# Four comparisons made one: wider VectorE instructions in the counting stage of a graph network kernel

## The chip, the cores and the metric

The kernel runs on one core of one Trainium2 chip. The metric is the device time of one execution in microseconds (us). The profiler's names stand for the engines: PE is TensorE's matmul and PEld its weight load, DVE is VectorE, ACT is ScalarE, POOL is GpSimd, SP is SyncE.

## What is computed

Four graph layers run over 12,500 nodes with 32 features and 400,000 edges sorted by destination; each layer is added to its input and normalized. Cut to what matters here:

```python
# layer 0: attention over the edges of each destination
h_src, h_dst = feat[src], feat[dst]
aij = (h_dst - h_src) @ (w2_W.T @ a_vec) + jnp.dot(a_vec, w2_b)
ss = h_src @ w2_W.T + w2_b
m = segment_max(aij, dst); aexp = jnp.exp(aij - m[dst])
alpha = aexp / segment_sum(aexp, dst)[dst]
out = segment_sum(alpha[:, None] * ss, dst) + feat @ w1_W.T + w1_b
# layer 1: three times the mean over the sources of each destination
for _ in range(3):
    x = segment_sum(x[src], dst) / denom
# layer 2: a small network on every edge, then segment_max
# layer 3: three times a normalized sum, norm[:, None] * x[src]
```

Layers 1 and 3 add up the same sources six times. The kernel therefore counts once, for blocks of edges of one destination, how often each node is a source, and keeps these counts as an 8-bit matrix in HBM. Layers 1 and 3 are then matmuls with that matrix.

## The kernel before

The program is a row of stages, each a block that all engines leave before the next begins: constants, slots and nodes, ends, `attend_and_count`, `finish_attention`, `propagate` (mean), `spread_nodes`, `judge_edges`, `finish_judging`, `propagate` (norm), output. The change lies in `attend_and_count`, which does two independent things side by side.

**Attention.** The edges are taken in 196 steps of 4 x 512. For each step POOL issues 16 indirect gathers (line 658), each of 128 table rows, whose row numbers it finds in the SBUF tile `ring`. The tile `rows` has two buffers: POOL may fill one while the other is packed. ACT packs the rows (line 789), PE transposes them into PSUM, and DVE runs `scan_scores` (a scan `peak`, three subtractions `args`, a copy) and, after ACT's exponentials, `scan_sums` (`value`, then the scans `den` and `num`). PE turns the sums back and ACT and SP put them out.

**Counting.** 490 sub-blocks of 32 tiles (`SUB` = 32) are each handled in four parts. ACT pairs two keys per tile, the high and the low part of the source's number (line 774). DVE's `compare` (line 723) makes one-hots of them: `hot_hi`, 98 wide, and `hot_lo`, 128 wide. PE multiplies the two (line 693), and ACT writes the sums as 8-bit numbers to `stage` (line 805), which SP stores. PE waits until both one-hots of a sub-block are whole (`hot` rises by one for each of the two), in either kernel.

The order of the work is written out by hand. A turn is 4 steps and 10 sub-blocks, shared as 2, 3, 2, 3; there are 49 turns. Within a step DVE runs all its `compare`s but the last, then `scan_scores`, the last `compare`, and `scan_sums`. So in a step of two, each `compare` is followed by one of the two scan parts. DVE's queue has no other work in this stage. POOL's queue holds nothing but the gathers; ahead of the 16 of a step it waits for `packed` and `listed` of the step two before. The matmuls, the stores and the loads are issued by other engines.

What the inputs of the DVE instructions are: the comparisons read the ramp and the paired keys, both in SBUF; `den` and `num` read two SBUF tiles; `args` reads `peak` and `neg`, both in SBUF, in its first subtraction (line 740); `peak`'s scan, the second subtraction and `value` have one input in PSUM.

Of the kernel before, what the change touches and what calls it, by code (L numbers as in the profile page):

```python
# [18 lines left out]
P = 128  # L19
# [4 lines left out]
SUB = 32  # L24
# [35 lines left out]
ALU = mybir.AluOpType  # L60
# [504 lines left out]
def attend_and_count(nc, sb, sem, pb, D, S):  # L565
# [38 lines left out]
    v = sem("attend_vector_step")  # L604
# [8 lines left out]
    hot = sem("matrix_one_hots_made")  # L613
# [2 lines left out]
    pair_stored = [sem(f"matrix_stage{w}_stored") for w in range(STAGES)]  # L616
    inject_zeroed = sem("spread_rows_zeroed")
    V = 3
    PIECE = SUB // 4
    TURNS = GROUP_CHUNKS // ATTEND_STEPS  # L620

    SHARE = [range(t * COUNT_SUBS // ATTEND_STEPS, (t + 1) * COUNT_SUBS // ATTEND_STEPS) for t in range(ATTEND_STEPS)]
# [3 lines left out]
    def step_of(i, t):  # L626

        return i * ATTEND_STEPS + t, t % 2, i * (ATTEND_STEPS // 2) + t // 2

    def sub_of(i, m):  # L630

        return i * COUNT_SUBS + m, m % 2, i * (COUNT_SUBS // 2) + m // 2
# [5 lines left out]
    def over_steps(eng, one):  # L638

        with eng.Fori(0, TURNS - 1) as i:  # L640
            for t in range(ATTEND_STEPS):
                one(i, t, False)
        for t in range(ATTEND_STEPS):
            one(TURNS - 1, t, t + 1 == ATTEND_STEPS)

    with nc.Block() as block:
        @block.gpsimd
        def _(pool):
            with pool.Fori(0, TURNS) as i:
                for t in range(ATTEND_STEPS):  # L650
                    _, u, n = step_of(i, t)
                    before = pool.snap(pool.to_reg(n))
                    pool.wait_ge(first_listed, 2)
                    pool.wait_ge(packed[u], before)
                    pool.wait_ge(listed[u], before)
                    for g in range(GROUPS):
                        for j in range(LANES):
                            nc.gpsimd.indirect_dma_start(out=rows[:, u, g, j, :], out_offset=None, in_=D.table0[:, :],  # L658
                                                         in_offset=rows_of(ring[:, u, g, j:j + 1])).then_inc(gathered[u], 16)
# [47 lines left out]
        @block.vector  # L707
        def _(dve):
            nc.vector.memset(zeros[:], 0.0)
            nc.vector.memset(peak[:, 0, 0:1], NEG)  # L710
            nc.vector.memset(num[:, 1, CHUNK - 1:CHUNK], 0.0)
            nc.vector.memset(den[:, 1, CHUNK - 1:CHUNK], 0.0).then_inc(begun, 1)
            dve.wait_ge(begun, 1)

            def compare(i, m):

                s, u, n = sub_of(i, m)
                dve.wait_ge(paired, s * 2 + 2)
                dve.wait_ge(counted[u], n * QUARTERS)
                for hots, ramp, two, width in ((hot_hi, S.ramp_hi, key2_hi, NH), (hot_lo, S.ramp_lo, key2_lo, P)):  # L720
                    for first in range(0, SUB, PIECE):
                        piece = slice(first, first + PIECE)
                        last = nc.vector.tensor_tensor(  # L723
                            hots[:, u, piece].rearrange("p v (h t) -> p v h t", t=2),
                            ramp[:].rearrange("p (h t) -> p h t", t=2).unsqueeze(1).to_broadcast([P, PIECE, width // 2, 2]),
                            two[:, u, piece].unsqueeze(2).to_broadcast([P, PIECE, width // 2, 2]), ALU.is_equal)
                    last.then_inc(hot, 1)

            def scan_scores(i, t):
                c, u, n = step_of(i, t)  # L730
                dve.wait_ge(v, c * V)
                dve.wait_ge(back[u], n)
                dve.wait_ge(flagged[u], n * 16 + 16)
                dve.wait_ge(turned[u], n + 1)

                nc.vector.tensor_tensor_scan(out=peak[:, u, 1:], data0=neg[:, u], data1=p_score[:],
                                             initial=peak[:, u, 0:1], op0=ALU.add, op1=ALU.max).then_inc(v, 1)
                dve.wait_ge(v, c * V + 1)

                nc.vector.tensor_tensor(args[:, u, 0], peak[:, u, 0:CHUNK], neg[:, u], ALU.add).then_inc(v, 1)  # L740
                nc.vector.tensor_tensor(args[:, u, 1], p_score[:], peak[:, u, 1:], ALU.subtract)
                dve.wait_ge(v, c * V + 2)
                nc.vector.tensor_tensor(args[:, u, 0], args[:, u, 0], peak[:, u, 1:], ALU.subtract).then_inc(exponents, 1)
                nc.vector.tensor_copy(peak[:, 1 - u, 0:1], peak[:, u, CHUNK:]).then_inc(v, 1)

            def scan_sums(i, t):
                c, u, n = step_of(i, t)
                dve.wait_ge(scanned, c * 2)
                dve.wait_ge(weighed, c + 1)
                nc.vector.tensor_tensor(value[:], weight[:, u, 1], p_val[:], ALU.mult).then_inc(used[u], 1)  # L750
                nc.vector.tensor_tensor_scan(out=den[:, u], data0=weight[:, u, 0], data1=weight[:, u, 1],
                                             initial=den[:, 1 - u, CHUNK - 1:], op0=ALU.mult, op1=ALU.add).then_inc(scanned, 1)
                dve.wait_ge(used[u], n + 1)
                nc.vector.tensor_tensor_scan(out=num[:, u], data0=weight[:, u, 0], data1=value[:],
                                             initial=num[:, 1 - u, CHUNK - 1:], op0=ALU.mult, op1=ALU.add).then_inc(scanned, 1)

            def one(i, t, is_last):
                for m in SHARE[t][:-1]:
                    compare(i, m)
                scan_scores(i, t)  # L760
                compare(i, SHARE[t][-1])
                scan_sums(i, t)

            over_steps(dve, one)
# [847 lines left out]
def graph_layers(nc, x, src, dst, attr, w1_W, w1_b, w2_W, w2_b, a, W1, b1, W2, b2, out, upto=99, only=None):  # L1612
# [22 lines left out]
    with ExitStack() as whole:  # L1635
# [44 lines left out]
        def matrix():  # L1680
            with ExitStack() as local:
                S.key_hi = keeper(local, nc.sbuf_tensor)("key_hi_all", [P, SLOTS + SUB], bf16)
                S.key_lo = keeper(local, nc.sbuf_tensor)("key_lo_all", [P, SLOTS + SUB], bf16)
                stage(prepare_slots_and_nodes)
                stage(prepare_ends)
                stage(attend_and_count)
            S.work = sb("work", [P, NH, FEAT], f32)
# [30 lines left out]
```

## Time and profile before

| what | value |
|---|---|
| median of 3 runs | 12,792.39 us (12,781.78 to 12,793.68) |
| the profiled execution's own time | 12,792.39 us |
| its span, first to last instruction | 12,790.7 us |
| mean granted TensorE clock | 0.728 |
| busy share: PE / DVE / ACT / POOL | 61% / 59% / 37% / 63% |
| `attend_and_count`, first to last gather's start | 346.7 to 4,798.8 us |

The page is read in this way. A group's row gives line, engine and operation, what is written and read with its shape, how often, then the busy time in us and the mean of one instruction in ns, and behind the second bar the idle time of the engine just before these instructions and who ended it. "issue" means that the profile shows nothing that the engine waited for. In a timeline row the first number is the start and the second how long it took; instructions of one kind in a row are merged, with their number as xN. Durations of neighbouring DVE instructions overlap a little in the records, as the next one is begun before the last one has drained.

### The profile page before, as it was taken

What the parts mean: (1) busy time and instruction counts of PE and PEld (TensorE: products, weight loads), DVE (VectorE), ACT (ScalarE), POOL (GpSimd) and SP (SyncE); (2) the same over time, 40 slices, a digit from 0 to 9 for tenths busy, and PEclk for the clock granted to TensorE, in tenths of its full rate; (3) what the DMA queues carried; (4) which work ended last, traced back from release to release, by engine and by line L of the source; (5) the groups of instructions that cost most, each with busy time, mean ns of one, the idle gap of its engine ahead of it and who ended that gap; (6) DMA issues with size and microseconds to landing.
All of it is one profiled execution on the core that took longest, in us unless ns stands there. A gap on an engine that the chain in (4) does not pass through costs nothing. (4 is left out here: it accounts for less than half of the span.)

```text
span 12790.7 us, 255586 instructions
## 1 busy us (share of the span) xinstructions
PE 7790.9 (61%) x99382; PEld 6461.1 (51%) x99382; DVE 7539.1 (59%) x10807; ACT 4788.1 (37%) x7104; POOL 8007.7 (63%) x7325
## 2 busy tenths in 40 slices
PE   2555555555555553999992444444444444499998
PEld 2455555555555553999891111111111111498998
DVE  4677777777777775777772333333333333677777
ACT  1445554545454543656560000000000000365655
POOL 6777777777777773324246777777777777342423
PEclk7555555555555556999996777777777777799999
DMA  5233333333233334989892222222222222598988
GB/s 97 84 99 96 97 98 95 97 96 100 93 100 96 97 93 160 366 333 367 330 367 43 65 65 65 65 65 65 65 66 66 66 65 58 209 368 332 372 332 306
DMA packets 940769, 1950.86 MB, mean 153 GB/s; under 512 B 315486, under 2 KB 538548, under 8 KB 940332
## 3 DMA queue, kind: packets, MB, share of 16 engines
q1 hardware_dynamic: 587723, 1664.30, 35.3%
q0 software_dynamic: 235776, 185.47, 8.9%
q10 hardware_dynamic: 117216, 100.45, 2.7%
q8 instruction: 26, 0.43, 0.0%
q14 instruction: 28, 0.22, 0.0%
HBM read 1571.46 MB, written 381.38 MB: 153 GB/s over the span
## 5 line engine op out<-in xcount | busy, mean ns | idle before, releaser
L658 POOL DMA_INDIRECT attend_and_count_rows<-table,attend_and_count_ring x3136 | 3442.3, 1098 | 1083.2 <-issue 1011.1
L1357 POOL DMA_INDIRECT judge_edges_src_rows<-table,judge_edges_ring x3136 | 2983.6, 951 | 965.5 <-issue 942.3
L1206 POOL DMA_INDIRECT base<-slot_sums,last_slot x588 | 1075.3, 1829 | 2440.0 <-DMA slot_sums<-propagate_mean_whole 1126.2
L693 PE MATMUL attend_and_count_counts<-attend_and_count_hot_hi,attend_and_count_hot_lo 128*128 128x98 bf16 x15680 | 1384.6, 267 | 1904.9 <-DVE attend_and_count_hot_lo L723 992.8
L693 PEld LDWEIGHTS attend_and_count_counts<-attend_and_count_hot_hi,attend_and_count_hot_lo 128*128 128x128 bf16 x15680 | 1166.4, 131 | 2122.0 <-DVE attend_and_count_hot_lo L723 1045.5
L1417 PE MATMUL judge_edges_p_hid<-judge_edges_attr_feat,judge_edges_w 128*128 128x512 f32 x784 | 614.6, 877 | 2293.3 <-DVE judge_edges_src_feat L1460 2293.3
L1112 PE MATMUL propagate_norm_p_dense<-propagate_norm_split,propagate_norm_part 128*128 128x96 bf16 x36456 | 1620.2, 207 | 234.0 <-ACT propagate_norm_part L1019 171.2
L1112 PE MATMUL propagate_mean_p_dense<-propagate_mean_split,propagate_mean_part 128*128 128x96 bf16 x36456 | 1620.2, 207 | 226.1 <-ACT propagate_mean_part L1019 170.7
L1112 PEld LDWEIGHTS propagate_norm_p_dense<-propagate_norm_split,propagate_norm_part 128*128 128x128 f16 x36456 | 1604.5, 99 | 235.8 <-ACT propagate_norm_part L1019 172.0
L1112 PEld LDWEIGHTS propagate_mean_p_dense<-propagate_mean_split,propagate_mean_part 128*128 128x128 f16 x36456 | 1604.5, 99 | 227.1 <-ACT propagate_mean_part L1019 170.8
L805 ACT CAST attend_and_count_stage<-attend_and_count_counts 128x784 uint8<-128x784 f32 x1960 | 1485.2, 812 | 340.6 <-PE attend_and_count_counts L693 334.3
L1417 PEld LDWEIGHTS judge_edges_p_hid<-judge_edges_attr_feat,judge_edges_w 128*128 128x128 f32 x784 | 193.8, 278 | 2595.1 <-issue 2595.1
L723 DVE TENSOR_TENSOR attend_and_count_hot_hi<-ramp_hi,attend_and_count_key_hi 128x784 bf16<-128x784 bf16 x1960 | 976.7, 559 | 758.5 <-ACT attend_and_count_key_lo L774 758.5
L1460 DVE STREAM_TRANSPOSE judge_edges_src_feat<-judge_edges_src_rows 128x512 f32<-128x512 f32 x196 | 202.9, 1035 | 2055.3 <-DMA judge_edges_src_rows<-table,judge_edges_ring 2055.3
L723 DVE TENSOR_TENSOR attend_and_count_hot_lo<-ramp_lo,attend_and_count_key_lo 128x1024 bf16<-128x1024 bf16 x1960 | 1231.8, 688 | 0.0
L1019 ACT CAST propagate_norm_part<-propagate_norm_raw 128x1536 uint16<-128x1536 uint8 x744 | 1057.5, 1472 | 102.5 <-ACT propagate_norm_whole L1070 61.9
L1019 ACT CAST propagate_mean_part<-propagate_mean_raw 128x1536 uint16<-128x1536 uint8 x744 | 1057.5, 1472 | 101.3 <-ACT propagate_mean_whole L1070 61.8
L1494 ACT ACTIVATE judge_edges_hidden<-judge_edges_p_hid,judge_edges_b 128x512 f32<-128x512 f32 x392 | 247.8, 683 | 1727.3 <-PE judge_edges_p_hid L1417 1727.3
L1487 ACT COPY judge_edges_ring<-src_all 128x16 int32 (+1 forms) x196 | 39.7, 204 | 2079.3 <-DMA judge_edges_src_rows<-table,judge_edges_ring 1938.0
L789 ACT COPY attend_and_count_pack<-attend_and_count_rows 128x512 f32<-128x512 f32 x392 | 222.8, 615 | 1201.9 <-DMA attend_and_count_rows<-table,attend_and_count_ring 1201.9
L1456 DVE TENSOR_TENSOR_SCAN judge_edges_dst_feat<-judge_edges_keep,judge_edges_dst_feat,judge_edges_firsts 128x512 f32<-128x512 bf16 x196 | 252.1, 1286 | 631.3 <-DMA judge_edges_neg<-neg_flags 627.5
L1417 PE MATMUL judge_edges_p_hid<-judge_edges_dst_feat,judge_edges_w 128*128 128x512 f32 x784 | 566.1, 815 | 0.0
(264 smaller groups left out, 12022.3 us busy)
## 6 DMA issues: line engine op xcount, KB each, us to landing
propagate_mean_raw<-matrix SPq DMA_DIRECT2D x372, 1568.0 KB, 8.7
propagate_norm_raw<-matrix SPq DMA_DIRECT2D x372, 1568.0 KB, 8.6
matrix<-attend_and_count_stage SPq DMA_DIRECT2D x245, 784.0 KB, 3.6
scan<-attend_and_count_out SPq DMA_DIRECT2D x196, 272.0 KB, 2.5
inject<-attend_and_count_zeros SPq DMA_DIRECT2D x49, 1024.0 KB, 4.6
attend_and_count_rows<-table,attend_and_count_ring POOLq DMA_INDIRECT x3136
judge_edges_src_rows<-table,judge_edges_ring POOLq DMA_INDIRECT x3136, 2.5
judge_edges_dst_rows<-inject SPq DMA_DIRECT2D x195, 256.0 KB
```

Source lines behind the costliest of these rows:

```text
L658: nc.gpsimd.indirect_dma_start(out=rows[:, u, g, j, :], out_offset=None, in_=D.table0[:, :], in_offset=rows_of(ring[:, u, g, j:j + 1])).th ...
L693: last = nc.tensor.matmul(counts[:, r % 2, k // 4, NH * (k % 4):NH * (k % 4) + NH], hot_lo[:, u, slot, :], hot_hi[:, u, slot, :], start=Tr ...
L723: last = nc.vector.tensor_tensor(hots[:, u, piece].rearrange("p v (h t) -> p v h t", t=2), ramp[:].rearrange("p (h t) -> p h t", t=2).unsq ...
L789: last = nc.scalar.copy(pack[:, u, :, w].rearrange("p j g f -> p g j f"), rows[:, u, :, :, FEAT * w:FEAT * (w + 1)])
L805: nc.scalar.copy(stage[:, w, :, at:at + SLOTS_Q].rearrange("p h (b v) -> p h b v", b=2), counts[:, r % 2, :, 0:4 * NH].rearrange("p b (v h ...
L1019: last = nc.scalar.copy(counts_as_bits(u % 2, side)[:, s], raw[:, u, s, side.start * PAIR:side.stop * PAIR].rearrange("p (h w t) -> p h t ...
L1112: last = nc.tensor.matmul(p_dense[:, u, 0:3 * FEAT], part[:, u % 2, h].rearrange("p t w -> p (t w)").bitcast(f16), split[:, h].rearrange(" ...
L1206: nc.gpsimd.indirect_dma_start(out=sums[:, h, :], out_offset=None, in_=D.slot_sums[0:blocks * BLOCK, :], in_offset=rows_of(S.last_slot[:, ...
L1357: nc.gpsimd.indirect_dma_start(out=src_rows[:, u, lane, :], out_offset=None, in_=D.table2[:, :], in_offset=rows_of(ring[:, u, lane:lane + ...
L1417: last = nc.tensor.matmul(p_hid[:, u % 2, half], w1[:, part, half], feat[:, u % 2], start=(part == 2), stop=(part == 0))
L1456: nc.vector.tensor_tensor_scan(out=dst_feat[:, u % 2], data0=keep[:, u], data1=firsts[:], initial=dst_feat[:, 1 - u % 2, CHUNK - 1:], op0= ...
L1494: last = nc.scalar.activation(hidden[:, u % 2, half], p_hid[:, u % 2, half], ACT.Relu, bias=b1[:, half:half + 1])
```

## The change

The loop that splits each comparison into four pieces of 8 tiles is taken out, and each one-hot of a sub-block is made by one instruction over its 32 tiles. Tiles, buffers, semaphores, the order of the two one-hots and all other engines' code stay as they are.

```diff
-    PIECE = SUB // 4
...
                 for hots, ramp, two, width in ((hot_hi, S.ramp_hi, key2_hi, NH), (hot_lo, S.ramp_lo, key2_lo, P)):
-                    for first in range(0, SUB, PIECE):
-                        piece = slice(first, first + PIECE)
-                        last = nc.vector.tensor_tensor(
-                            hots[:, u, piece].rearrange("p v (h t) -> p v h t", t=2),
-                            ramp[:].rearrange("p (h t) -> p h t", t=2).unsqueeze(1).to_broadcast([P, PIECE, width // 2, 2]),
-                            two[:, u, piece].unsqueeze(2).to_broadcast([P, PIECE, width // 2, 2]), ALU.is_equal)
-                    last.then_inc(hot, 1)
+                    nc.vector.tensor_tensor(
+                        hots[:, u].rearrange("p v (h t) -> p v h t", t=2),
+                        ramp[:].rearrange("p (h t) -> p h t", t=2).unsqueeze(1).to_broadcast([P, SUB, width // 2, 2]),
+                        two[:, u].unsqueeze(2).to_broadcast([P, SUB, width // 2, 2]), ALU.is_equal).then_inc(hot, 1)
```

## Rows read from the trace of the kernel before

**Rows 1.** The page: the gathers of two stages, and ACT's wait for them
```profile
L658 POOL DMA_INDIRECT attend_and_count_rows<-table,attend_and_count_ring x3136 | 3442.3, 1098 | 1083.2 <-issue 1011.1
L1357 POOL DMA_INDIRECT judge_edges_src_rows<-table,judge_edges_ring x3136 | 2983.6, 951 | 965.5 <-issue 942.3
...
L789 ACT COPY attend_and_count_pack<-attend_and_count_rows 128x512 f32<-128x512 f32 x392 | 222.8, 615 | 1201.9 <-DMA attend_and_count_rows<-table,attend_and_count_ring 1201.9
```

**Rows 2.** GpSimd's waits over the whole span: total us, times, longest
```profile
POOL attend_and_count_rows L658 <- issue: 1011.1, 3135, 3.9
...
POOL attend_and_count_rows L658 <- ACT attend_and_count_ring L823: 72.1, 1, 72.1
```

**Rows 3.** All gathers of line 658: duration ns min/median/max, first and last start
```profile
L658 POOL DMA_INDIRECT attend_and_count_rows<-table,attend_and_count_ring x3136: 940/944/4064, 346.7 to 4798.8; - x196
```

**Rows 4.** One stretch: busy us (instructions) of PE, PEld, DVE, ACT, POOL; clock, DMA, GB/s
```profile
2500.00:2900.00 400.00, 232.70 (x1910) 213.53 (x1911) 302.08 (x494) 199.46 (x374) 309.20 (x283) 0.57 0.31 96
```

**Rows 5.** GpSimd in order of time, one step of the stage (start, us)
```profile
2502.69 0.95 POOL L658 DMA_INDIRECT attend_and_count_rows<-table,attend_and_count_ring  x1 [0.30 <-issue]
2503.95 1.95 POOL L658 DMA_INDIRECT attend_and_count_rows<-table,attend_and_count_ring  x1 [0.30 <-issue]
...
2515.17 0.95 POOL L658 DMA_INDIRECT attend_and_count_rows<-table,attend_and_count_ring  x1 [0.30 <-issue]
...
2517.68 1.21 POOL L658 DMA_INDIRECT attend_and_count_rows<-table,attend_and_count_ring  x1 [0.30 <-issue]
...
2523.12 1.37 POOL L658 DMA_INDIRECT attend_and_count_rows<-table,attend_and_count_ring  x1 [0.30 <-issue]
```

**Rows 6.** VectorE in order of time, the same step
```profile
2503.89 1.25 DVE L754 TENSOR_TENSOR_SCAN attend_and_count_num<-attend_and_count_weight,attend_and_count_num,attend_and_count_value 128x512 f32<-128x512 f32 x1
2505.81 2.00 DVE L723 TENSOR_TENSOR attend_and_count_hot_hi<-ramp_hi,attend_and_count_key_hi 128x784 bf16<-128x784 bf16 x4 [0.67 <-ACT attend_and_count_key_lo L774]
2507.72 2.53 DVE L723 TENSOR_TENSOR attend_and_count_hot_lo<-ramp_lo,attend_and_count_key_lo 128x1024 bf16<-128x1024 bf16 x4
2514.32 1.28 DVE L736 TENSOR_TENSOR_SCAN attend_and_count_peak<-attend_and_count_neg,attend_and_count_peak,attend_and_count_p_score 128x512 f32<-128x512 bf16 x1 [4.07 <-PE attend_and_count_p_score L670]
...
2517.51 1.99 DVE L723 TENSOR_TENSOR attend_and_count_hot_hi<-ramp_hi,attend_and_count_key_hi 128x784 bf16<-128x784 bf16 x4
2519.42 2.53 DVE L723 TENSOR_TENSOR attend_and_count_hot_lo<-ramp_lo,attend_and_count_key_lo 128x1024 bf16<-128x1024 bf16 x4
...
2522.47 1.27 DVE L751 TENSOR_TENSOR_SCAN attend_and_count_den<-attend_and_count_weight,attend_and_count_den 128x512 f32<-128x512 f32 x1
```

**Rows 7.** Line 723's comparisons: duration ns min/median/max
```profile
L723 DVE TENSOR_TENSOR attend_and_count_hot_hi<-ramp_hi,attend_and_count_key_hi x1960: 530/559/640, 369.6 to 4823.3; 128x784 bf16<-128x784 bf16 x196
L723 DVE TENSOR_TENSOR attend_and_count_hot_lo<-ramp_lo,attend_and_count_key_lo x1960: 673/684/740, 371.5 to 4825.6; 128x1024 bf16<-128x1024 bf16 x196
```

**Rows 8.** Both engines in a later stage with long VectorE instructions
```profile
10867.98 3.42 DVE L1581 TENSOR_TENSOR finish_judging_part<-finish_judging_cut,finish_judging_both 128x3136 f32<-128x3136 f32 x1
10868.62 3.61 POOL L1565 DMA_INDIRECT finish_judging_best_node<-scan,last_edge  x1 [0.30 <-issue]
...
10872.83 3.43 DVE L1581 TENSOR_TENSOR finish_judging_more<-finish_judging_cut,finish_judging_both 128x3136 f32<-128x3136 f32 x1
10873.78 3.30 POOL L1565 DMA_INDIRECT finish_judging_best_node<-scan,last_edge  x1 [0.30 <-issue]
10876.30 3.43 DVE L1583 TENSOR_TENSOR finish_judging_part<-finish_judging_part,finish_judging_more 128x3136 f32<-128x3136 f32 x1
10877.38 3.15 POOL L1565 DMA_INDIRECT finish_judging_best_node<-scan,last_edge  x1 [0.31 <-issue]
```

**Rows 9.** GpSimd's longest kind of gather, and VectorE beside it
```profile
2548.64 1.97 DVE L723 TENSOR_TENSOR attend_and_count_hot_hi<-ramp_hi,attend_and_count_key_hi 128x784 bf16<-128x784 bf16 x4
...
2549.77 4.06 POOL L658 DMA_INDIRECT attend_and_count_rows<-table,attend_and_count_ring  x1 [0.30 <-issue]
...
2550.53 2.48 DVE L723 TENSOR_TENSOR attend_and_count_hot_lo<-ramp_lo,attend_and_count_key_lo 128x1024 bf16<-128x1024 bf16 x4
```

## The prediction

> **What bounds the kernel now.** I read the page first, for the stage and the gathers. The stages follow one another, so what counts is what paces `attend_and_count`. DVE is busy there for 302 of 400 us and POOL for 309 [rows 4], and by these shares neither is full. The waits decide. POOL sat idle between its 3,136 gathers for 1,011.1 us, every time for "issue", some 0.30 us a time [rows 2, 5]; it waited for another engine once, ahead of the first gather. From the first gather's start to the last's 4,798.8 - 346.7 = 4,452 us pass [rows 3], and 3,442.3 busy + 1,011.1 idle = 4,453 [rows 1, 2]. So the stage is POOL's queue from end to end. The other side of it: ACT stood still for 1,201.9 us waiting for gathered rows, 6.1 us in each of 196 steps [rows 1]. That is the slack of ACT, PE and DVE behind POOL. A step takes 4,452 / 196 = 22.7 us, which is sixteen times 1.42.
>
> Next I asked why a gather takes 1,098 ns here, but 951 in `judge_edges` [rows 1], with a median of 944 in the stage itself [rows 3]. The mean lies above the median through some long ones: (3,442.3 - 3,136 x 0.944) / 196 = 481.9 / 196 = 2.46 us a step. In order of time the long ones lie on certain DVE instructions. A gather at 2503.95 began 0.06 us into `num` and took 1.95, 1.01 over; it was let go 1.07 us into `num`. One at 2523.12 began 0.65 us into `den` and took 1.37, 0.43 over, so let go at 1.08. One at 2517.68 was 0.17 us into the first piece of a `hot_hi` and was 0.27 over, which ends at 0.44, when that piece gives way to the next. One at 2515.17 ran inside `peak`'s scan of 1.28 us and took 0.95, nothing over [rows 5, 6]. `num`, `den` and the comparisons read two SBUF tiles; `peak`'s scan has an input in PSUM. So a gather that is started under a DVE instruction with two SBUF inputs waits till that instruction is about done, be it long or short.
>
> **The change, part by part.** *Fewer instructions.* From medians, 240 elements more cost 684 - 559 = 125 ns, 0.521 ns each, and 151 ns are fixed [rows 7]. An instruction of 3,136 elements should show 1.785 us and one of 4,096 elements 2.285 us. Neighbours overlap by 0.08 us: four pieces last 2.00 us, not 4 x 0.559 = 2.236 [rows 6, 7]. So from start to start `hot_hi` goes from 4 x 0.478 = 1.91 (2505.81 to 2507.72 [rows 6]) to 1.70 us, `hot_lo` from 4 x 0.604 = 2.42 to 2.20. A `compare` takes 3.90 us, not 4.33, and 490 of them save DVE some 210 us. All of that is hidden: POOL covers it, and ACT's 6.1 us a step were there before. Were POOL's pace gone, up to these 210 us would show. PE's start is the same in either kernel, since it always waited for both whole one-hots, and DVE hands them over 0.4 us earlier.
>
> *Longer blocks for POOL.* This is the part on the path. An unhindered gather starts 0.944 + 0.305 = 1.25 us after the one before. Before, a gather caught in a comparison waited for the rest of one piece, at most 0.44 us in `hot_hi`. Now it waits for the rest of the whole instruction. By rows 5 and 6 the block ends some 0.04 us ahead of the next start, so 1.66 us into the new `hot_hi` and 2.16 us into the new `hot_lo`.
> - `hot_hi`: it is longer than 1.25 us, so one gather always starts in it, at a point between 0 and 1.25 us. It waits between 1.66 and 0.41 us, in the middle 1.04. Where it falls is set by landings and ACT's queue, and I take it as even.
> - `hot_lo`: the next gather starts 1.25 us after that one is let go, which is 1.66 + 1.25 - 1.70 = 1.21 us into `hot_lo`, and it waits 2.16 - 1.21 = 0.95 us.
>
> No comparison of this length is in the stage, but the trace has the case elsewhere, with two-input instructions of 3.42 us. A gather begun 0.64 us into one took 3.61 us, 2.67 over, which ends 3.31 us into it. Where two such instructions follow each other, one gather is let through between them, and the next, begun 1.08 us into the second, takes 3.15 us [rows 8]. That is just the pattern assumed above.
> - The scans: after a `compare` that stands ahead of `scan_sums`, the next gather comes 1.21 us after `hot_lo`'s end, 0.6 us into `den` (`value` lies between, has a PSUM input and takes some 0.6), and waits 0.47. The one after it is at 1.13 us in `num`, past the 1.07 at which the block ended. The first `args` subtraction adds about 0.56 / 1.25 x 0.28 = 0.13.
>
> The sum per step: 2.5 compares x (1.04 + 0.95) + 0.47 + 0.13 = 5.58 us, against 2.46 now. That is 3.12 us x 196 = +611 us, all on POOL's queue and so on the path. Bounds: every first gather let off lightly gives 2.5 x (0.41 + 0.95) + 0.60 = 4.00, +302 us; each caught at the very start gives 2.5 x (1.66 + 0.95) + 0.60 = 7.13, +915 us. The profiled execution's time is the median itself, 12,792 (span 12,790.7 and 1.7 around it), so 13,403; I say 13,400.
>
> *A rule against it.* The Trainium skill, "SBUF — State Buffer", section "Who interferes with whom", says that a DVE instruction with two SBUF inputs contends with a GpSimd instruction that reads SBUF, and that the shared pair is held for the whole instruction. The same section lets `tensor_tensor` not stall DMAs, on the inference that descriptor generation needs only the write interface. By the first rule the sum is the +611 above, by the second it is 0. The trace sides with the first: 2.67 us over under a `tensor_tensor` [rows 8].
>
> **The rivals.**
> - *No change.* The gathers' waits have another cause than the comparisons (their rows in HBM, the queue), or a block is cut off however long the instruction. Then POOL still paces and the 210 us of DVE stay hidden: 12,792. For it speaks that half of the gathers show no wait at all; against it, that the one begun under `peak`'s scan has none while those under two-SBUF-input instructions do [rows 5, 6], and the long ones [rows 8]. Chance 0.05. The second rule of the skill's page would make it so.
> - *Faster.* A gather is let in at points within a long instruction, as it is between pieces now, so that what it loses goes with the time that DVE holds two inputs. That time falls from 4.33 to 3.90 us per compare, by a tenth. The comparisons' share of the loss is at most (2.46 - 0.60) / 2.5 = 0.74 us per compare, so 0.074 x 490 = 36 us come back: 12,756. It decides if a merged `compare` costs POOL under 0.74 us in all. Against it: the 1.01 us in `num` and the 2.67 us in rows 8 were single waits through one instruction. Chance 0.04.
> - *POOL is not let in between the two.* The gather at 2549.77 took 4.06 us and ended only with the last piece of `hot_lo`; it was passed over at several ends of pieces [rows 9]. If every gather caught in `hot_hi` waited to `hot_lo`'s end, a compare would cost 1.04 + 2.20 = 3.24 us, a step 8.7, and the whole 6.24 x 196 = +1,223: 14,015. Against it: the median of 944 [rows 3] and the case where one got through between two long ones [rows 8]. Chance 0.05.
> - The change doing nothing at all is excluded, as the split is plain in the count of 1,960 each.
>
> **How the numbers follow.** The main case has 0.85, its time 13,400, its range 13,090 to 13,710 from the two bounds. Since it holds over 8 in 10 by itself, that is the range given. What this kernel's measurement can tell from no change is about 0.2%, 26 us. Slower: 0.85 + 0.05 + 0.01 for smaller losses = 0.91; same 0.05; faster 0.04.
>
> **What would show it.** 490 comparisons of each kind, near 1.785 and 2.285 us. The gathers' median still 0.944, but their mean from 1.098 to (2,960 + 5.58 x 196) / 3,136 = 1.29 us, with a maximum for single blocks near 2.6 in `hot_hi`. The idle time before them still "issue", some 1,011 us. First to last gather about 5,063 us. DVE's busy time some 210 us less, and ACT's wait for gathered rows longer by about as much as the stage. All later stages unchanged. The prediction is wrong if gathers under a merged comparison stay below 1.4 us, if POOL begins to wait for `packed`, or if the points at which gathers fall into `hot_hi` bunch at one end.

## The result and the profile after

| | us |
|---|---|
| before | 12,793.03, median of 4 runs (12,781.78 to 12,799.42) |
| changed | 13,236.4, median of 4 runs (13,234.04 to 13,245.45) |
| ratio changed / before | 1.0347, 95% interval 1.0333 to 1.0362 |

The change makes the kernel 443 us slower. The forecast was 13,400, with a range of 13,090 to 13,710.

The first profile of the changed kernel has a span of 14,030 us, some 790 more than its timed runs. Its gathers in the counting stage are those of the clean profile below, but in `judge_edges` POOL also waited 568 us for ACT, and that stage was long. These are its rows of the page for the gathers of the two stages:

```profile
L657 POOL DMA_INDIRECT attend_and_count_rows<-table,attend_and_count_ring x3136 | 3921.7, 1251 | 1073.4 <-issue 1001.7
L1353 POOL DMA_INDIRECT judge_edges_src_rows<-table,judge_edges_ring x3136 | 3029.0, 966 | 1535.5 <-issue 955.9
```

The same kernel was run once more at the end (13,252.78, median of 4, ratio 1.0381, 1.0363 to 1.0398, against 12,766.3 on that chip), with a profile whose `judge_edges` is as before. All rows of the changed kernel from here on are of that profile. The page, in answer to [rows 1]:

```profile
L657 POOL DMA_INDIRECT attend_and_count_rows<-table,attend_and_count_ring x3136 | 3920.6, 1250 | 1074.3 <-issue 1002.8
L1353 POOL DMA_INDIRECT judge_edges_src_rows<-table,judge_edges_ring x3136 | 2976.3, 949 | 965.2 <-issue 941.5
```

GpSimd's waits, and all gathers of the stage (duration min/median/max, first and last start), in answer to [rows 2] and [rows 3]:

```profile
POOL attend_and_count_rows L657 <- issue: 1002.8, 3135, 2.1
```

```profile
L657 POOL DMA_INDIRECT attend_and_count_rows<-table,attend_and_count_ring x3136: 938/945/2507, 351.0 to 5273.5; - x196
```

The stage is POOL's queue as before: 3,920.6 busy + 1,002.8 idle = 4,923 us, and from the first gather's start to the last's 5,273.5 - 351.0 = 4,922.5 us pass, 470 more than the 4,452 before. The idle time is still all "issue". `judge_edges`' gathers are where they were, 949 ns against 951. So the whole loss is in the length of the gathers, 1,250 ns against 1,098, while their median is still 945.

One stretch of 400 us, in answer to [rows 4], and the comparisons, in answer to [rows 7]:

```profile
2500.00:2900.00 400.00, 204.03 (x1726) 186.58 (x1727) 255.72 (x206) 180.18 (x339) 318.90 (x256) 0.59 0.30 87
```

```profile
L720 DVE TENSOR_TENSOR attend_and_count_hot_hi<-ramp_hi,attend_and_count_key_hi x490: 1778/1791/1850, 374.0 to 5294.9; 128x3136 bf16<-128x3136 bf16 x164
L720 DVE TENSOR_TENSOR attend_and_count_hot_lo<-ramp_lo,attend_and_count_key_lo x490: 2277/2284/2287, 375.7 to 5296.6; 128x4096 bf16<-128x4096 bf16 x164
```

DVE is busy for 256 of 400 us, before it was 302. ACT's wait for gathered rows grew from 1,201.9 to 1,716.2 us, by 514, so that ACT, PE and DVE stand further behind POOL than before. The comparisons last 1.79 and 2.28 us, as forecast (1.785 and 2.285). In order of time, in answer to [rows 5] and [rows 6], POOL and DVE together through one `compare` and the scans:

```profile
2499.44 1.78 DVE L720 TENSOR_TENSOR attend_and_count_hot_hi<-ramp_hi,attend_and_count_key_hi 128x3136 bf16<-128x3136 bf16 x1
...
2500.63 1.41 POOL L657 DMA_INDIRECT attend_and_count_rows<-table,attend_and_count_ring  x1 [0.30 <-issue]
2501.14 2.29 DVE L720 TENSOR_TENSOR attend_and_count_hot_lo<-ramp_lo,attend_and_count_key_lo 128x4096 bf16<-128x4096 bf16 x1
2502.34 1.90 POOL L657 DMA_INDIRECT attend_and_count_rows<-table,attend_and_count_ring  x1 [0.30 <-issue]
...
2503.94 1.28 DVE L747 TENSOR_TENSOR_SCAN attend_and_count_den<-attend_and_count_weight,attend_and_count_den 128x512 f32<-128x512 f32 x1
2504.54 1.42 POOL L657 DMA_INDIRECT attend_and_count_rows<-table,attend_and_count_ring  x1 [0.30 <-issue]
```

A gather that starts 1.19 us into `hot_hi` takes 1.41, 0.47 over. The next starts 1.20 us into `hot_lo` and takes 1.90, 0.96 over. The third starts 0.60 us into `den` and is 0.48 over. In another `compare` the first gather falls earlier into `hot_hi`, at 0.53 us, and is 1.14 over:

```profile
2526.34 1.78 DVE L720 TENSOR_TENSOR attend_and_count_hot_hi<-ramp_hi,attend_and_count_key_hi 128x3136 bf16<-128x3136 bf16 x1
...
2526.87 2.08 POOL L657 DMA_INDIRECT attend_and_count_rows<-table,attend_and_count_ring  x1 [0.30 <-issue]
```

### The profile page after: what moved, and what is told of

It reads as the page before. It is cut to its first block and busy times, and to the rows that moved or that the text cites. A ratio compares the mean times of both kernels' runs of the same rounds, so it can differ in the third digit from the quotient of the medians.

```text
span 14030.5 us, 252646 instructions
## 1 busy us (share of the span) xinstructions
PE 7954.3 (57%) x99382; PEld 6496.0 (46%) x99382; DVE 7349.7 (52%) x7867; ACT 4832.8 (34%) x7104; POOL 8433.5 (60%) x7325
## 5 line engine op out<-in xcount | busy, mean ns | idle before, releaser
L657 POOL DMA_INDIRECT attend_and_count_rows<-table,attend_and_count_ring x3136 | 3921.7, 1251 | 1073.4 <-issue 1001.7
L692 PE MATMUL attend_and_count_counts<-attend_and_count_hot_hi,attend_and_count_hot_lo 128*128 128x98 bf16 x15680 | 1434.1, 269 | 2323.8 <-ACT attend_and_count_stage L801 1399.5
L1202 POOL DMA_INDIRECT base<-slot_sums,last_slot x588 | 976.0, 1660 | 2668.1 <-DMA slot_sums<-propagate_mean_whole 1236.7
L801 ACT CAST attend_and_count_stage<-attend_and_count_counts 128x784 uint8<-128x784 f32 x1960 | 1533.5, 812 | 917.6 <-PE attend_and_count_counts L692 507.3
L1413 PE MATMUL judge_edges_p_hid<-judge_edges_attr_feat,judge_edges_w 128*128 128x512 f32 x784 | 560.1, 804 | 1808.9 <-issue 1017.5
L1463 DVE TENSOR_TENSOR_SCAN judge_edges_best<-judge_edges_neg,judge_edges_best,judge_edges_p_msg 128x512 f32<-128x512 bf16 x196 | 246.6, 1258 | 2480.4 <-remote 1945.5
L720 DVE TENSOR_TENSOR attend_and_count_hot_hi<-ramp_hi,attend_and_count_key_hi 128x3136 bf16<-128x3136 bf16 x490 | 878.7, 1793 | 1140.3 <-issue 616.5
L1422 PE MATMUL judge_edges_p_msg<-judge_edges_hidden,judge_edges_w 128*128 128x512 f32 x784 | 527.8, 810 | 1060.9 <-ACT judge_edges_hidden L1490 617.0
L720 DVE TENSOR_TENSOR attend_and_count_hot_lo<-ramp_lo,attend_and_count_key_lo 128x4096 bf16<-128x4096 bf16 x490 | 1119.2, 2284 | 0.0
L1422 PEld LDWEIGHTS judge_edges_p_msg<-judge_edges_hidden,judge_edges_w 128*128 128x128 f32 x784 | 183.7, 248 | 1327.8 <-issue 816.3
```

The costliest lines, as they stand in the source:

```text
L692: last = nc.tensor.matmul(counts[:, r % 2, k // 4, NH * (k % 4):NH * (k % 4) + NH], hot_lo[:, u, slot, :], hot_hi[:, u, slot, :], start=Tr ...
L720: nc.vector.tensor_tensor(hots[:, u].rearrange("p v (h t) -> p v h t", t=2), ramp[:].rearrange("p (h t) -> p h t", t=2).unsqueeze(1).to_br ...
L801: nc.scalar.copy(stage[:, w, :, at:at + SLOTS_Q].rearrange("p h (b v) -> p h b v", b=2), counts[:, r % 2, :, 0:4 * NH].rearrange("p b (v h ...
L1202: nc.gpsimd.indirect_dma_start(out=sums[:, h, :], out_offset=None, in_=D.slot_sums[0:blocks * BLOCK, :], in_offset=rows_of(S.last_slot[:, ...
L1413: last = nc.tensor.matmul(p_hid[:, u % 2, half], w1[:, part, half], feat[:, u % 2], start=(part == 2), stop=(part == 0))
L1422: last = nc.tensor.matmul(p_msg[:, u % 2], w2[:, half], hidden[:, u % 2, half], start=(half == 0), stop=(half == HALVES - 1))
```

## Experiments

Theory A: a gather that starts while DVE runs an instruction with two SBUF inputs waits for the rest of that instruction, and POOL paces the stage. Rival B: the loss comes from DVE's own chain or the hand-over of the one-hots. "Stage" below is the time from the first gather's start to the last's. "Over" is (POOL's busy time for the gathers - 3,136 x 0.944) / 196, the waits in us a step; it is 2.46 in the kernel before and (3,920.6 - 2,960.4) / 196 = 4.90 in the changed one. The rows are all gathers of the stage (duration ns min/median/max, first and last start). The median of the kernel before on the same chip was 12,771.02 for the first four experiments, 12,775.05 for the next four, 12,766.47 for the last three.

**One part of the change at a time.** Only `hot_hi` whole, or only `hot_lo`:

```diff
-                for hots, ramp, two, width in ((hot_hi, S.ramp_hi, key2_hi, NH), (hot_lo, S.ramp_lo, key2_lo, P)):
+                for hots, ramp, two, width, PIECE in ((hot_hi, S.ramp_hi, key2_hi, NH, SUB), (hot_lo, S.ramp_lo, key2_lo, P, SUB // 4)):
```

> Only hot_hi is one instruction; hot_lo stays in four pieces. Theory A (a gather started under a comparison waits for the rest of that instruction): hot_hi costs POOL what it costs in the changed kernel, about 0.76 us per compare; the next gather starts 1.21 us into hot_lo, right at the seam of its second and third piece (2 x 0.604 us), and waits either nothing or 0.55 us. That is 0.8 to 1.3 us per compare against 0.74 before, so 0 to +270 us, about 12,920 us. Rival B (the loss comes from the hand-over to PE or from DVE's own chain, not from POOL): DVE is freed of 0.2 us per compare, so no change or up to 100 us faster, 12,690 to 12,790.

```profile
L657 POOL DMA_INDIRECT attend_and_count_rows<-table,attend_and_count_ring x3136: 940/944/2557, 346.1 to 4915.7; - x196
```

Measured: 12,897.06, ratio 1.0099 (1.0082 to 1.0116), +126 us. Stage 4,569.6 us, over (3,572.0 - 2,960.4) / 196 = 3.12. Only A gives the sign, and the time is near the middle of its range; B is out. The middle is in part luck: in the trace the gathers that begin under the whole `hot_hi` wait 1.08 us per compare, not 0.76, and none waits under the pieces of `hot_lo`, where 0 or 0.55 had been expected.

The other way round, `SUB // 4` for `hot_hi` and `SUB` for `hot_lo`:

> Only hot_lo is one instruction; hot_hi stays in four pieces. Theory A: the gathers leave hot_hi at a seam of its pieces and meet hot_lo at 0.26, 0.74 or 1.21 us, so they wait 1.9, 1.4 or 0.95 us of its 2.16 us block, with some 0.3 us in hot_hi before: about 1.6 us per compare against 0.74, +410 us, about 13,200 us (13,050 to 13,350): nearly the whole loss of the change. Rival B: no change or up to 100 us faster, 12,690 to 12,790.

```profile
L657 POOL DMA_INDIRECT attend_and_count_rows<-table,attend_and_count_ring x3136: 940/945/2860, 345.6 to 5293.1; - x196
```

Measured: 13,272.36, ratio 1.0391 (1.0373 to 1.0408), +501 us. Stage 4,947.5 us, over 5.03. The loss from `hot_lo` alone is a little more than that of the whole change. The two parts don't add up (126 + 501 against 443 to 486), and by A they should not: a whole `hot_hi` lets its gather go at its own end, so that the next meets `hot_lo` at 1.20 us and waits 0.96. With pieces in `hot_hi` the gathers come to `hot_lo` earlier, at 0.25, 0.73 or 1.21 us (251, 155 and 81 of them), as expected, and wait longer, up to 1.92 (the longest gather took 2.86).

**Other numbers of pieces.** Two, and in the experiment after it eight (`SUB // 8`):

```diff
-    PIECE = SUB // 4
+    PIECE = SUB // 2
```

> Each comparison in two pieces of 16 tiles. Theory A: blocks of 0.84 us in hot_hi and 1.09 us in hot_lo, about 1.1 us lost per compare against 0.74, +170 us, 12,960 us (12,880 to 13,080). If POOL's loss went with the whole time of DVE's comparisons and not with the length of one, it would fall by 3 per cent: 12,780. Rival B: 12,660 to 12,790, as DVE is freed of 0.28 us per compare.

```profile
L658 POOL DMA_INDIRECT attend_and_count_rows<-table,attend_and_count_ring x3136: 940/945/1976, 347.5 to 5026.3; - x196
```

Measured: 13,017.39, ratio 1.0187 (1.017 to 1.0204), +246 us; stage 4,678.8, over 3.67. The sign is A's, the size 1.4 times what A gave.

> Each comparison in eight pieces of 4 tiles (0.27 and 0.34 us from start to start). Theory A: a gather waits for the rest of a short piece, about 0.13 us, three or four times in a compare, 0.4 us per compare against 0.74; -170 us, 12,620 us (12,540 to 12,740): faster than both kernels. DVE's extra 0.55 us per compare lies in the 6.1 us a step for which ACT waits for rows. Rival B, or a loss that goes with DVE's whole time: slower than before, up to +270 us, 12,800 to 13,060.

```profile
L658 POOL DMA_INDIRECT attend_and_count_rows<-table,attend_and_count_ring x3136: 940/947/4603, 350.3 to 5255.1; - x196
```

Measured: 13,252.65, ratio 1.0378 (1.0351 to 1.0404), +482 us, the opposite of what A said. Over is (3,901.6 - 2,960.4) / 196 = 4.80, and the longest gather took 4.6 us. A wait for the rest of a piece of 0.3 us can't be that long. In order of time, DVE and POOL of that kernel:

```profile
2512.47 2.27 DVE L723 TENSOR_TENSOR attend_and_count_hot_hi<-ramp_hi,attend_and_count_key_hi 128x392 bf16<-128x392 bf16 x8 [7.71 <-ACT attend_and_count_key_lo L774]
...
2514.65 2.77 DVE L723 TENSOR_TENSOR attend_and_count_hot_lo<-ramp_lo,attend_and_count_key_lo 128x512 bf16<-128x512 bf16 x8
2514.77 3.47 POOL L658 DMA_INDIRECT attend_and_count_rows<-table,attend_and_count_ring  x1 [0.30 <-issue]
```

The gather starts 0.12 us into the first piece of `hot_lo` and takes 3.47 us, 2.53 over. The eight pieces end at 2514.65 + 2.77 = 2517.42, and the gather ends 0.82 us later. A gather let go at the end of a comparison needs just that: the one at 2502.34 above ends at 2504.24, 0.81 us after `hot_lo`'s end. So this one was passed over at all seven seams. Counted over the stage, 257 gathers are over by more than 2 us, by 713 us in sum, 3.64 us a step; what is left, 1.17 us a step, is what A allows for short pieces (0.4 x 2.5 and the scans' 0.6 at most). The kernel before has 36 such gathers with 112 us, of which [rows 9] show one, the changed kernel has none. All 36 and all 257 got in at the end of the last piece of `hot_lo`, and none at a seam before it. This gave theory C: at the seam of two instructions with two SBUF inputs a waiting gather may be passed over, and it then stays out till DVE comes to an instruction of another kind, or to none.

**POOL's pace taken away.** Half of the gathers of each step are left out (the rows of two quarters of the edges are zeros), in the kernel before and in the changed one:

```diff
-                    for g in range(GROUPS):
+                    for g in range(GROUPS - 2):
...
-                act.wait_ge(gathered[u], n * (16 * EACH) + 16 * EACH)
+                act.wait_ge(gathered[u], n * (16 * 8) + 16 * 8)
```

> The kernel before with 8 of the 16 gathers of a step left out (the rows of the third and fourth quarter are zeros, so the attention of half the edges is left out). It takes POOL's pace away: eight gathers and their waits make some 12.5 us a step, under the 22.7 - 6.1 = 16.6 us that ACT, PE and DVE needed behind POOL. Theory A: the stage falls to 16.6 to 18 us a step, 11,600 to 11,900 us. It is the base for the next run.

> The same 8 gathers left out of the changed kernel. Theory A (the loss comes only through POOL's pace): with POOL no longer the pace the loss is gone, and DVE's 0.43 us per compare show in part: equal to the run with half the gathers of the kernel before, or up to 210 us faster. Rival B (the loss comes from the hand-over of whole one-hots or DVE's own chain): some 440 us slower than that run, as in the full kernels.

All gathers of the one kernel and of the other, and POOL's longest wait for another engine in each (total us, times, longest):

```profile
L659 POOL DMA_INDIRECT attend_and_count_rows<-table,attend_and_count_ring x1568: 940/1246/5243, 349.7 to 3993.2; - x196
```

```profile
POOL attend_and_count_rows L659 <- ACT attend_and_count_ring L795: 683.5, 192, 10.4
```

```profile
L658 POOL DMA_INDIRECT attend_and_count_rows<-table,attend_and_count_ring x1568: 938/1388/4832, 351.3 to 3910.2; - x196
```

```profile
POOL attend_and_count_rows L658 <- ACT attend_and_count_ring L791: 643.8, 187, 6.4
```

Measured: 12,004.0 (0.939, 0.9375 to 0.9406) and 11,896.81 (0.931, 0.9294 to 0.9325). With the gathers halved the change makes the kernel 107 us faster. POOL waits for ACT in nearly every step, 684 and 644 us, while ACT waits for gathered rows once in the one kernel and twice in the other (12.0 and 14.9 us in all). So the gathers, long as they are (medians 1.25 and 1.39 us), no longer pace the stage. The loss exists only where POOL paces; what the fewer instructions give shows where it does not, half of the 210 us of DVE. The first kernel came out above its range (11,600 to 11,900): the stage takes 3,643.5 / 196 = 18.6 us a step, where the slack behind POOL had let me expect 16.6 to 18.

The second kernel shows besides that whole comparisons don't keep a gather from being passed over. Its longest gather took 4.83 us, 3.89 over, while the longest comparison lasts 2.28. Another of these:

```profile
435.03 1.26 DVE L752 TENSOR_TENSOR_SCAN attend_and_count_num<-attend_and_count_weight,attend_and_count_num,attend_and_count_value 128x512 f32<-128x512 f32 x1
436.17 4.82 POOL L658 DMA_INDIRECT attend_and_count_rows<-table,attend_and_count_ring  x1 [0.30 <-issue]
436.20 1.76 DVE L722 TENSOR_TENSOR attend_and_count_hot_hi<-ramp_hi,attend_and_count_key_hi 128x3136 bf16<-128x3136 bf16 x1
437.89 2.28 DVE L722 TENSOR_TENSOR attend_and_count_hot_lo<-ramp_lo,attend_and_count_key_lo 128x4096 bf16<-128x4096 bf16 x1
```

It began at the end of `num`, 0.03 us ahead of `hot_hi`, and got in only at the end of `hot_lo`, 3.88 us over. 89 gathers of this kernel do that, 97 others that began at the same place did not wait at all, and 7 that began in `hot_hi` were passed over at its end. In the kernel before with half the gathers 287 of 1,568 were passed over. In the full changed kernel 195 gathers begin at that place in `num`, but the next comparison follows 5 us later or more.

**No inputs.** The changed kernel with a fill in place of each comparison; the one-hots, and with them the counts, are left out.

```diff
-                    nc.vector.tensor_tensor(
-                        hots[:, u].rearrange("p v (h t) -> p v h t", t=2),
...
+                    nc.vector.memset(hots[:, u], 0.0).then_inc(hot, 1)
```

> The changed kernel with each comparison replaced by a fill of zeros of the same tile, an instruction without inputs (the one-hots and so the counts are left out). Theory A (a gather waits for an instruction with two SBUF inputs): no waits under the fills, however long; only den's and args' remain, 0.6 us a step against 2.46; about -365 us against the kernel before, 12,400 us. If it is any long DVE instruction that holds POOL, the gathers' mean stays above 1.1 us.

```profile
L657 POOL DMA_INDIRECT attend_and_count_rows<-table,attend_and_count_ring x3136: 939/945/1551, 348.8 to 4399.6; - x196
```

The fills, from the groups of DVE in the first 3,650 us of the stage:

```profile
L720 DVE MEMSET attend_and_count_hot_lo<- 128x2048 uint32 x438 | 773.1, 1765 | 164.5 <-issue 164.5
L720 DVE MEMSET attend_and_count_hot_hi<- 128x1568 uint32 x438 | 597.9, 1365 | 700.0 <-ACT attend_and_count_key_lo L767 628.3 <-issue 63.5 <-ACT attend_and_count_key_hi L767 8.2
```

Measured: 12,376.14, ratio 0.9686 (0.967 to 0.9702), -399 us. The fills last 1.37 and 1.77 us each, longer than any piece before, and hold nobody: the gathers' mean is 961 ns and over is (3,013.6 - 2,960.4) / 196 = 0.27. A little less was left than expected, 0.27 against 0.6, and 399 us were gained against 365. What counts is not the length alone. (Whether the fill is quicker than the comparison does not matter here, as POOL paces.)

That it is the two SBUF inputs, the kernel before shows in two instructions of one operation, shape and length. The first `args` (line 740) reads two SBUF tiles, the second (line 741) one in SBUF and one in PSUM. One gather begins 0.18 us into the first, another 0.18 us into the second:

```profile
2466.89 0.69 DVE L740 TENSOR_TENSOR attend_and_count_args<-attend_and_count_peak,attend_and_count_neg 128x512 f32<-128x512 f32 x1
2467.07 1.33 POOL L658 DMA_INDIRECT attend_and_count_rows<-table,attend_and_count_ring  x1 [0.30 <-issue]
...
2516.25 0.68 DVE L741 TENSOR_TENSOR attend_and_count_args<-attend_and_count_p_score,attend_and_count_peak 128x512 f32<-128x512 f32 x1
2516.43 0.95 POOL L658 DMA_INDIRECT attend_and_count_rows<-table,attend_and_count_ring  x1 [0.30 <-issue]
```

The first is 0.39 us over, the second not at all. Of the gathers that begin between 0.03 and 0.5 us into the one or the other, 46 of 46 wait under line 740 and none of 48 under line 741.

**Seams.** A one-element fill behind each piece:

```diff
                             two[:, u, piece].unsqueeze(2).to_broadcast([P, PIECE, width // 2, 2]), ALU.is_equal)
-                    last.then_inc(hot, 1)
+                        at = first // PIECE + (SUB // PIECE if width == P else 0)
+                        if first + PIECE == SUB:
+                            last.then_inc(hot, 1)
+                        mark = nc.vector.memset(tick[:, at:at + 1], 0.0)
+                mark.then_inc(ticked, 1)
```

`ticked` is waited for ahead of the next `compare`, so that the fills of a column stay in order.

> The kernel before with a one-element fill (no input) behind each of the four pieces. Theory C, made after the run with eight pieces: at a seam between two two-input instructions a waiting gather is sometimes passed over, and then stays out until an instruction of another kind comes; a fill at each seam lets it in. In the kernel before 36 gathers were over by more than 2 us, 112 us in sum, and that should go: -60 to -110 us, about 12,690 us, the longest gather under 2 us. Theory A alone, with no passing over: no change, and slower if DVE's 0.5 us more per compare counted.

```profile
L660 POOL DMA_INDIRECT attend_and_count_rows<-table,attend_and_count_ring x3136: 938/946/1425, 350.4 to 4646.2; - x196
```

Measured: 12,634.66, ratio 0.9887 (0.9871 to 0.9904), -140 us. No gather takes over 1.43 us, over is 1.60. POOL's busy time fell by 168 us, more than the 112 us of long waits. The rest is at `num`: the waits of gathers that begin under it were 77 us in the kernel before and are 0.1 us here. Before, 73 gathers began on average 0.057 us into `num` and waited 1.0 us each; here 92 begin on average 0.048 us into it and none waits. So a shift of the gathers by some 10 ns was worth about 70 us.

The same with eight pieces:

> Eight pieces per comparison, each followed by a one-element fill. With eight pieces alone 257 gathers were over by more than 2 us, 713 us in sum, and all others together by 228 us, 1.2 us a step. Theory C: the fills let every waiting gather in at the next seam, the 713 us go, and the stage falls by some 650 us against eight pieces alone: 12,550 to 12,620 us, as long as DVE (some 21 us of a step by then) does not become the pace; if it does, 12,650 to 12,800. If passing over has nothing to do with the kind of the next instruction: 13,250, as with eight pieces.

```profile
L660 POOL DMA_INDIRECT attend_and_count_rows<-table,attend_and_count_ring x3136: 938/966/1829, 350.7 to 4628.2; - x196
```

Measured: 12,613.62, ratio 0.988 (0.9863 to 0.9896), -153 us, and 639 less than eight pieces alone. Over falls from 4.80 to 1.46. It does not reach the 1.17 counted above.

The changed kernel's whole comparisons, each with a fill (`PIECE = SUB`):

> The changed kernel with a one-element fill behind each whole comparison. In the changed kernel no gather was passed over; its loss is the length of the blocks. Theory C: no gain, 13,200 to 13,260 us. If the fills of the four-piece kernel had helped in another way than by letting gathers in at seams, this one would gain as well, 140 us: 13,100.

```profile
L660 POOL DMA_INDIRECT attend_and_count_rows<-table,attend_and_count_ring x3136: 938/945/2557, 350.6 to 5264.3; - x196
```

Measured: 13,243.42, ratio 1.0374 (1.0356 to 1.0391). As expected, nothing: its waits are the blocks themselves.

Four pieces, with fills only behind the last piece of `hot_hi` and the last of `hot_lo`:

```diff
-                        mark = nc.vector.memset(tick[:, at:at + 1], 0.0)
+                        if first + PIECE == SUB:
+                            mark = nc.vector.memset(tick[:, at:at + 1], 0.0)
```

> Four pieces, with fills only behind the last piece of hot_hi and the last of hot_lo. Theory C: a gather passed over in hot_hi gets in at the fill behind it, at most 1.9 us and not 4.1 after it came; the 112 us of long waits shrink to some 40, while a gather passed over within hot_lo is helped by nothing: 12,700 us, between the kernel before and the one with eight fills a compare (12,635).

```profile
L660 POOL DMA_INDIRECT attend_and_count_rows<-table,attend_and_count_ring x3136: 938/944/1924, 349.0 to 4636.4; - x196
```

Measured: 12,616.79, ratio 0.9881 (0.9864 to 0.9897), -150 us. It is as fast as eight fills a compare, where I had expected half their gain. POOL's busy time fell by 177 us: the 112 us of long waits are gone, and those at `num` fell from 77 to 1, which the expectation did not count. The longest gather, of 1.92 us, waited for `num`. Just one was passed over, in `hot_hi`:

```profile
4491.08 1.97 DVE L727 TENSOR_TENSOR attend_and_count_hot_hi<-ramp_hi,attend_and_count_key_hi 128x784 bf16<-128x784 bf16 x4
4492.21 1.65 POOL L660 DMA_INDIRECT attend_and_count_rows<-table,attend_and_count_ring  x1 [0.30 <-issue]
```

It was 0.71 over, so let go at 4492.92, at the end of `hot_hi` where the fill stands. The 36 of the kernel before, begun at the same place, waited to the end of `hot_lo`.

That gather is what C expects, but it is one. For the rest, the runs with fills don't separate two causes. Either a fill lets a waiting gather in, or the fills only move the places at which gathers begin, as they did at `num`. All 36 of the kernel before began 0.19 to 0.20 us into the third piece of `hot_hi`, where 40 gathers begin in all; with eight fills two begin there, with two fills three. In the kernel with eight pieces 228 of the 257 began 0.10 to 0.12 us into one of the last four pieces of `hot_hi` or the first of `hot_lo`, where 483 gathers begin; with its fills none does. That the long waits go with the fills is measured; that the fills end them at the seam is argued.

Together with the eight pieces and their fills it is the fastest version found, 1.2% under the kernel before, for two one-element instructions more in a `compare`.

The last run was the changed kernel again, whose profile stands at the top:

> The changed kernel once more, for a profile in which the stages behind the counting stage are as long as before. In the first profile of it the counting stage grew by 469 us, but the span by 1,240, of which judge_edges and its neighbours had 770 us that the timed runs do not have. Every theory expects 13,220 to 13,250 us here; a counting stage of some 4,900 us from the first gather's start to the last's, with a mean gather of 1.24 to 1.25 us, and all later stages within some 10 us of the kernel before. If judge_edges is long again, the change reaches beyond its stage.

Measured: 13,252.78, as said, 3 us above what was expected, with a stage of 4,922.5 us and a mean gather of 1,250 ns, as expected. `judge_edges` is as long as before, so its length in the first profile was not the change's; what caused it stays open.

## Why the prediction was right, point by point

*What bounds.* POOL's queue paces the stage in all kernels but those with half the gathers, in which the same change gains 107 us. This step held.

*Fewer instructions.* 1.79 and 2.28 us, against 1.785 and 2.285 forecast; from `hot_hi`'s start to `hot_lo`'s 2501.14 - 2499.44 = 1.70 us, as forecast. The DVE time freed was hidden, as said.

*Longer blocks.* The block ends 1.66 to 1.67 us into `hot_hi` (1.19 + 0.47, 0.53 + 1.14) and 2.16 us into `hot_lo` (1.20 + 0.96), where 1.66 and 2.16 were worked out from the pieces. `hot_lo`'s term, 0.95 us per compare, measured 0.96 in these rows and 0.95 over the stage, `den`'s 0.47 measured 0.48. The term for `args` counts its first instruction alone (in the code an addition). The third reads two SBUF tiles as well, but in neither kernel does a gather begin inside it, so that it adds nothing; 0.12 were measured for 0.13.

*The step that missed* is the size of the term for `hot_hi`, "in the middle 1.04", taken from places spread evenly over 1.25 us. It made the point forecast +611 us where 443 and 486 were measured. In the turn from 2499 to 2588 us the ten waits under `hot_hi` are 0.47, 0.78, 0.45, 1.14, 0.62, 0.47, 0.80, 0.61, 1.14 and 0.75 us, mean 0.72. The places bunch late, at 0.52 to 1.25 us. Over the whole stage 459 of the 535 gathers that begin under `hot_hi` begin 0.5 us into it or later, and their waits are 0.78 us per compare. The gathers are not random against DVE: the block at the end of one `compare` sets them in step with DVE, and they come to the next `hot_hi` at a few fixed places. In a `compare` right behind `args` it is 0.53 or 1.19 us. Some fall just at the start of `hot_hi` and pass. The prediction named this bunching as what could make it wrong; it came, and the time stayed in the range only because the range allowed for every place. With the stage's 0.78 and 0.95 per compare, 2.5 x (0.78 + 0.95) + 0.48 + 0.12 is 4.9 us a step, and 4.90 were measured, where 5.58 were forecast. (4.90 - 2.46) x 196 = 478 us, against 470 in the stage and 443 and 486 in the two sets of timed runs.

*The rivals.* No change: excluded by the rows and by the fills in place of comparisons. The Trainium skill, "SBUF — State Buffer", section "Who interferes with whom", infers that `tensor_tensor` doesn't stall DMAs because descriptor generation needs the write interface only; here the gathers waited 0.96 us under each whole `hot_lo`. Its other rule, that DVE instructions with two SBUF inputs contend with GpSimd's reads and the loser waits for the whole instruction, agrees with the waits here, 1.90 us for a gather begun 1.20 us into `hot_lo`, but for those of the gathers that were passed over, which waited for more than one. Faster: the time for which DVE holds two inputs fell by a tenth, and the loss doubled. POOL kept out through both comparisons: not in the changed kernel, where no gather was over by more than 1.56 us. The mechanism is real all the same. With eight pieces it costs 3.6 us a step, and with whole comparisons and half the gathers 96 of 1,568 were kept out. The prediction set it aside because rows 8 show a gather let in between two long instructions; that this also held for every gather of the changed kernel was in part luck, as it depends on where the gathers happen to begin.

*What stays open.* When a waiting gather is passed over. In the kernel before it came to those that started some 0.2 us into the third piece of `hot_hi`, in the one with eight pieces mostly to those 0.10 to 0.12 us into a piece, and in the one with whole comparisons and half the gathers to those just ahead of `hot_hi`, while others at the same places got in at the next end or did not wait. Whether a fill opens the seam or moves the gathers is open as well. Which of POOL's accesses waits was not tried either.

## What to carry to other kernels

Where POOL's gathers pace a stage, look at what DVE runs beside them, and not at its busy time: an instruction with two SBUF inputs holds a gather up until it ends, so its length is the price, and it goes up as instructions are merged for their fixed cost. Merging is right where POOL has slack, as the kernels with half the gathers show. Long series of short two-input instructions are no cure in themselves. Look at the longest gather, not only at the median: if it took longer than the longest instruction beside it can explain, gathers are passed over, and a one-element fill of 0.06 us between the instructions is worth a try. Here it gave 140 to 153 us against the kernel before.

## What was not expected of the hardware

A gather can be passed over at the seam of two back-to-back two-input instructions: up to 4.6 us for one that takes 0.94 alone, 257 times in 3,136 with pieces of 0.27 and 0.34 us, 36 times with pieces of 0.48 and 0.60. With whole comparisons it never happened in the full kernel, but 96 times in 1,568 with half the gathers, up to 4.8 us. With one-element fills in all the seams it was not seen (longest gather 1.43 us with four pieces, 1.83 with eight), though gathers then also began at other places. And the finest split is not limited by DVE yet: with eight pieces and sixteen fills DVE is busy for 343 of 400 us, with four pieces and eight fills for 316, at all but the same time:

```profile
2500.00:2900.00 400.00, 238.67 (x1973) 218.34 (x1972) 343.33 (x1601) 207.00 (x385) 303.59 (x295) 0.58 0.34 98
```

```profile
2500.00:2900.00 400.00, 240.89 (x1967) 220.55 (x1967) 315.79 (x876) 209.81 (x391) 304.49 (x293) 0.56 0.34 99
```
